# A layer of graph attention and FFN in fp32: the order of VectorE, TensorE and ScalarE at two places

## The chip, the cores and the metric

One core of a Trainium2 chip runs the whole program. The metric is the device time of one execution in microseconds (us), lower is better. The kernel before takes 391.48 us, the median of three runs (390.88 to 392.81).

## The reference, cut to what matters

```python
x = x + gnn(layernorm(x), edges)      # x: 384 x 1024, 12288 edges with types 1 to 4 (0 is read as 4)
x = x + ffn(layernorm(x))

def gnn(x, ...):
    q, k, v = x @ wq.T + bq, x @ wk.T + bk, x @ wv.T + bv
    q2, k2, v2 = q @ wiq.T + biq, k @ wik.T + bik, v @ wiv.T + biv     # 16 heads of 64
    w = softplus(edge_type_weights)                                    # 4 numbers
    mask = full((384, 384), -inf); mask[src, dst] = w[edge_type - 1]   # the last edge of a cell wins
    mask[i, i] = w[3] where it is still -inf
    scores = q2 @ k2.T / 8 + mask                                      # per head
    return (softmax(scores) @ v2) @ wo.T + bo
```

The FFN has ternary weights with scales, a gated first layer, two hidden layers with GELU and an output layer. The change doesn't touch it.

## The kernel before, in words

Every fp32 matrix product is made of three products of high and low parts (`w_hi`, `w_lo` and so on): ScalarE rounds a tile to its high part, VectorE or GpSimd takes the rest as the low part. Weights come in 72 units of 128 x 1024 through a ring of four buffers (`stage`). A unit that multiplies 384 nodes is 24 passes of TensorE ("by weight", L1191). The five engines are programmed by hand, each with its own list of instructions, and meet at semaphores; the order of those lists is what the change edits. SyncE and ScalarE issue DMAs on a queue of their own, GpSimd on a third.

The program runs through these stages: layernorm and transposes (to 20 us), values (units 0 to 15), queries and keys (units 16 to 31), attention over 8 pairs of heads (units 32 to 47, the second projections of keys and queries, in turn), output product (units 48 to 55), layernorm, FFN.

**Startup.** ScalarE's list begins with the DMA of the four edge weights (`etw`), that of the edge types, then Exp and Ln of the softplus (L508, L511), each with its table load, with the DMA of the edges' nodes (`turns_i`) between them. Only then comes the square root of the layernorm (`deviation`, L526), with another table load. VectorE's list begins with a wait for `etw` and two operations for the softplus (L771, L773), ahead of the statistics of the first 128 nodes. `w8`, the scaled edge weights, is made within the layernorm (L780, L785). GpSimd makes from them one value for each edge (`evalue`, L449 to L453).

**The mask.** For each group of three edge tiles VectorE finds the edges that no later edge of the tile overwrites (`compare`, `keep`), and writes their cells (`locate`, L851). GpSimd scatters the values of 90 edge tiles by indirect DMAs (L464) into three tables in DRAM, each tile after its cells. When all have landed it reads the tables back: the first 128 rows of all three (`over`, `over_last`, semaphore `mask_in[0]`, L468 and L469), then the other rows (`mask_in[1]`, three DMAs of L471). VectorE lays each table over `mask8`, with three predicated copies for each of the three row tiles (`lay_over(s)`, L1048).

**Start of attention.** TensorE has made the first keys, first queries and second keys (units 32 to 34). VectorE makes the low parts of the first keys and queries, with the low parts of three weight units between them (`split_ahead(8, 0)` to `(8, 2)`), and of the second keys (`keys_lo(1, 1)`). Then it lays over row tile 0, adds the mask to the scores of head 0 there and takes their maximum (`mask_scores(0, 0, 0)`, L985), and does row tile 1 and row tile 2 in the same way. A head's scores of a row tile are written by TensorE to bank 2 + s (`scores`, L1288); head 1 uses the same banks as head 0, so it waits for `mask_scores` of head 0 on that tile. Before, TensorE's list is: scores of head 0, the first 8 passes of the second queries (unit 35, `inner(U_AT + 3, ...)`), scores of head 1, the other 16 passes, 15 passes of the third keys, then the transposes of the probabilities of head 0 (`turn_probs`, L1301) and the product with the values (`weigh`, L1311).

In a pair, ScalarE's list is: the three exponentials of the odd head (L608), the high part of the next queries (L602), the high part of a weight unit (L515), the high parts of the even head's transposed probabilities (L614). VectorE's is `normalise` and the odd head's `mask_scores`, low parts of the queries, `probs_lo` (L1001).

**SyncE's list** at this point: a load of unit 41 into the ring (`load(9, 1)`), which waits until 38 low parts of weights are done (that is, for `split_ahead(8, 2)`), and behind it the two DMAs that copy the second keys' high and low parts to the other 64 partitions (`copy_keys(1, 1)`, L350 and L352). TensorE's scores of head 2 wait for both.

## Time and profile before

| what | value |
|---|---|
| median of three runs | 391.48 us |
| profiled execution | 393.1 us, of which the span is 391.3 us |
| TensorE busy | 363.8 us (93%) |
| VectorE busy | 301.7 us (77%) |
| ScalarE busy | 210.2 us (54%) |
| GpSimd busy | 192.3 us (49%) |
| chain that ended last | PE 69%, DVE 16%, ACT 6%, issue 6%, DMA 2% |

TensorE holds most of the chain that ended last. Where that chain leaves it, another engine sets the time: at the start (to 16.6 us), at the start of attention (172.6 to 182.2 us), and within each pair of heads after that.

### The profile page before, as it was taken

Reading aid. Unit: us, or ns where it says so; the run is one execution under the profiler, and the core shown is the slowest. Engines: PE = TensorE matmul, PEld = TensorE weight load, DVE = VectorE, ACT = ScalarE, POOL = GpSimd, SP = SyncE. Lnnn points to the kernel's source line nnn. Section 1 sums busy time; section 2 is a strip of 40 time slices with the busy share of each in tenths; the row PEclk is TensorE's granted clock in tenths of the full one; section 3 lists DMA queues with packets and bytes.
Section 4 is the critical chain, followed back from the end, with each engine's and each line's share of the span. In section 5 each row is a group of like instructions: output and inputs, shape, how many; then the busy total and the mean of one; then the engine's idle time right before and its main releaser. Section 6 shows DMA issues by size and latency. Waiting matters only on the chain.

```text
span 391.3 us, 6184 instructions
## 1 busy us (share of the span) xinstructions
PE 363.8 (93%) x1970; PEld 334.8 (86%) x1970; DVE 301.7 (77%) x824; ACT 210.2 (54%) x372; POOL 192.3 (49%) x176
## 2 busy tenths in 40 slices
PE   5599999999999999985999999999998998999896
PEld 5489998889999999984998898998876886898774
DVE  2897889868997994668497887876967798777737
ACT  3746343343334324434588688877875753864540
POOL 7656767666776757512234432442341100999200
PEclk9599999999999999997999999999999999899899
DMA  7946435444333333594831333314318342340004
GB/s 238 368 132 161 141 108 198 128 161 108 110 108 109 108 109 108 169 308 82 181 101 55 97 112 91 94 60 130 108 54 322 110 168 103 92 178 0 2 2 161
DMA packets 18717, 50.60 MB, mean 129 GB/s; under 512 B 5072, under 2 KB 6288, under 8 KB 18688
## 3 DMA queue, kind: packets, MB, share of 16 engines
q1 hardware_dynamic: 14432, 46.39, 36.3%
q0 software_dynamic: 3824, 3.39, 4.3%
q10 hardware_dynamic: 432, 0.44, 0.3%
q8 instruction: 17, 0.28, 0.3%
q14 instruction: 12, 0.10, 0.1%
HBM read 43.68 MB, written 3.39 MB: 120 GB/s over the span
## 4 chain that ended last, share of the span: by engine, by line
PE 69%; DVE 16%; ACT 6%; issue 6%; DMA 2%; DVEq 1%; ACTq 0%
PE bank L1191 31%; PE bank L1205 14%; PE bank L1423 10%; DVE prob L985 4%; PE bank L1311 4%; PE bank L1458 3%; PE bank L1288 2%; PE bank L1301 2%; DVE k_lo L965 2%; PE bank L1258 2%; DMA spx<-in_etw 2%; ACT q L602 1%; ACT prob L608 1%; DVE mask L1048 1%; DVE prob L996 1%
## 5 line engine op out<-in xcount | busy, mean ns | idle before, releaser
L464 POOL DMA_INDIRECT table<-evalue,cell x90 | 95.0, 1055 | 41.4 <-issue 21.1
L515 ACT ACTIVATE w_hi<-stage 128x1024 fp32r<-128x1024 f32 x56 | 59.1, 1057 | 18.2 <-PE bank L1205 17.8
L481 POOL TENSOR_TENSOR w_lo<-stage,w_hi 128x1024 fp32r<-128x1024 f32 x14 | 33.5, 2395 | 63.2 <-ACT w_hi L515 63.2
L1191 PE MATMUL bank<-xt_hi,w_hi 128*128 128x384 f32 x184 | 61.6, 335 | 0.0
L1191 PE MATMUL bank<-xt_hi,w_lo 128*128 128x384 f32 x184 | 61.5, 334 | 0.0
L1191 PE MATMUL bank<-xt_lo,w_hi 128*128 128x384 f32 x184 | 61.5, 334 | 0.0
L715 DVE TENSOR_TENSOR w_lo<-stage,w_hi 128x1024 fp32r<-128x1024 f32 x39 | 46.6, 1196 | 6.3 <-ACT w_hi L515 6.3
L555 ACT ACTIVATE qk_hi<-bank,col 128x384 fp32r<-128x384 f32 x24 | 14.0, 582 | 65.5 <-PE bank L1191 63.1
L1191 PE MATMUL bank<-qk_hi,w_lo 128*128 128x384 f32 x128 | 44.4, 347 | 0.0
L1191 PE MATMUL bank<-qk_hi,w_hi 128*128 128x384 f32 x128 | 44.3, 346 | 0.0
L1191 PE MATMUL bank<-qk_lo,w_hi 128*128 128x384 f32 x128 | 43.7, 341 | 0.0
L1001 DVE TENSOR_TENSOR pt_lo<-bank,pt_hi 128x384 fp32r<-128x384 f32 x48 | 24.4, 548 | 21.0 <-ACT pt_hi L614 21.0
L608 ACT ACTIVATE prob<-prob,negmax 128x384 f32<-128x384 f32 x48 | 29.2, 610 | 17.1 <-DVE negmax L985 16.9
L1191 PEld LDWEIGHTS bank<-xt_lo,w_hi 128*128 128x128 f32 x184 | 34.5, 188 | 0.0
L1191 PEld LDWEIGHTS bank<-xt_hi,w_hi 128*128 128x128 f32 x184 | 34.5, 188 | 0.0
L1191 PEld LDWEIGHTS bank<-xt_hi,w_lo 128*128 128x128 f32 x184 | 34.5, 188 | 0.0
L835 DVE SCALAR_TENSOR_TENSOR junk<-rows,codes,later 128x128 bf16<-128x128 f32 x90 | 26.8, 348 | 0.0
L892 DVE SCALAR_TENSOR_TENSOR qk_lo<-bank,col,qk_hi 128x384 fp32r<-128x384 f32 x24 | 14.8, 615 | 15.3 <-ACT qk_hi L555 15.3
L500 POOL TENSOR_TENSOR w_lo_b<-stage_b,w_hi_b 128x1024 fp32r<-128x1024 f32 x5 | 12.5, 2523 | 26.3 <-DVE xn L760 26.3
L985 DVE CUSTOM_DVE_ANT_0 prob<-bank,mask 128x384 f32<-128x384 f32 x48 | 24.7, 546 | 0.7 <-DVE mask L1048 0.7
L1191 PEld LDWEIGHTS bank<-qk_hi,w_hi 128*128 128x128 f32 x128 | 24.8, 194 | 0.0
L1191 PEld LDWEIGHTS bank<-qk_hi,w_lo 128*128 128x128 f32 x128 | 24.8, 194 | 0.0
(170 smaller groups left out, 896.5 us busy)
## 6 DMA issues: line engine op xcount, KB each, us to landing
stage<-in_weights SPq DMA_DIRECT2D x64, 512.0 KB, 3.4
stage_b<-in_weights SPq DMA_DIRECT2D x8, 512.0 KB, 5.0
table<-zeros SPq DMA_DIRECT2D x3, 576.0 KB, 12.2
xs<-in_x SPq DMA_DIRECT2D x3, 512.0 KB, 6.6
k_hi<-k_hi SPq DMA_DIRECT2D x8, 192.0 KB, 4.4
k_lo<-k_lo SPq DMA_DIRECT2D x8, 192.0 KB, 4.7
xs<-in_bo POOLq DMA_DIRECT2D x3, 512.0 KB, 7.1
out<-yt SPq DMA_DIRECT2D x6, 256.0 KB, 2.0
```

Source lines behind the costliest of these rows:

```text
L464: pool.indirect_dma_start(out=table, out_offset=bass.IndirectOffsetOnAxis(ap=cell[:, t:t + 1], axis=0), in_=evalue[:, t:t + 1], in_offset= ...
L481: pool.tensor_tensor(w_lo[:, slot], stage[:, slot], f32(w_hi[:, slot]), ALU.subtract).then_inc(lo_ready, 1)
L515: nc.scalar.activation(w_hi[:, slot], stage[:, slot], ACT.Copy).then_inc(hi_ready, 1)
L608: nc.scalar.activation(prob[:, hh, s], prob[:, hh, s], ACT.Exp, scale=-1.0, bias=negmax[:, hh, s:s + 1], accum_out=psums[:, hh, s:s + 1]). ...
L715: nc.vector.tensor_tensor(w_lo[:, slot], stage[:, slot], f32(w_hi[:, slot]), ALU.subtract).then_inc(lo_ready, 1)
L835: nc.vector.scalar_tensor_tensor(out=out_d, in0=rows[:, p % 2, TURNS * d:TURNS * to], scalar=codes[:, TURNS * t:TURNS * t + 1], in1=later[ ...
L985: nc.vector.tensor_tensor_reduce(prob[:, hh, s], bank[2 + s][:, 0:NODES], mask8[:, s], -SCALE, 3e38, ALU.add, ALU.min, negmax[:, hh, s:s + ...
L1001: nc.vector.tensor_tensor(pt_lo[:, m], bank[PROB_BANKS[hh][m]][:, 0:NODES], f32(pt_hi[:, m]), ALU.subtract).then_inc(pt_l, 1)
L1191: last = nc.tensor.matmul(dst[:, 0:NODES], wp[:, slot, w], ap[:, a0 + k], start=n == 0, stop=n == last_n)
L1205: last = nc.tensor.matmul(dst[:], ap[:, a0 + k, a], wp[:, slot, c], start=k == 0 and m == 0, stop=k == 2 * pairs - 1 and m == 2)
L1311: last = nc.tensor.matmul(bank[7][:, 0:NODES], v2[:, m, h], pt[:, m], start=m == 0 and n == 0, stop=m == NT - 1 and n == 1)
L1423: last = nc.tensor.matmul(dst[:, 0:NODES], hi[:, u % RING, columns(k)], acts[m][:, a0 + k], start=k == 0 and m == 0, stop=k == kt - 1 and ...
```

## The change

It has two parts.

At the startup, ScalarE issues the DMA of the nodes first, then types, then `etw`; Exp and Ln move behind the first layernorm and its transposes. On VectorE the two first operations of the softplus move behind the first low part of weights, ahead of the low parts of the transposed nodes; `w8` and the edge values move behind the first `locate`. GpSimd no longer makes the values: it prepares four masks of types (`is_type`) instead, and VectorE makes the values from them in four operations.

At the start of attention, VectorE lays over row tiles 0 and 1 first, masks the scores of tile 0, makes the low parts of the second keys, lays over tile 2, masks tiles 1 and 2, and only then makes the low part of unit 37 (`split_ahead(8, 2)`). TensorE computes all 24 passes of the second queries around the scores of head 0, ahead of the scores of head 1.

```diff
@@ gpsimd
+            pool.wait_ge(turns_in, 16)
+            pool.tensor_copy(turns[:], turns_i[:]).then_inc(e_ready, 1)
+            pool.wait_ge(e_ready, 3)
+            pool.tensor_scalar(codes[:], turns[:, 0], float(NODES), None, ALU.mult).then_inc(e_ready, 1)
             pool.wait_ge(types_in, 16)
             pool.tensor_copy(types[:], types_i[:]).then_inc(e_ready, 1)
...
-            pool.wait_ge(w8_ready, 2)
-            pool.tensor_scalar(evalue[:], place_of[:], 0.0, w8[:, 0:1], ALU.is_equal, ALU.mult).then_inc(values, 1)
-            for n in range(1, 4):
-                pool.tensor_scalar(epart[:], place_of[:], float(n), w8[:, n:n + 1], ALU.is_equal, ALU.mult).then_inc(values, 1)
-                pool.wait_ge(values, 2 * n)
-                pool.tensor_tensor(evalue[:], evalue[:], epart[:], ALU.add).then_inc(values, 1)
-                pool.wait_ge(values, 2 * n + 1)
+            pool.wait_ge(ends_ready, 1)
+            for n in range(4):
+                pool.tensor_scalar(is_type[:, n], place_of[:], float(n), None, ALU.is_equal).then_inc(e_ready, 1)
+            pool.tensor_copy(ends[:], turns[:, :, STILES * TURNS:ETILES * TURNS:TURNS]).then_inc(ends_ready, 1)
             pool.memset(mask8[:], -ABSENT).then_inc(absent_set, 1)
+            pool.wait_ge(values, 4)
@@ scalar
+            act.dma_start(turns_i[:], edge_turns).then_inc(turns_in, 16)
+            act.dma_start(types_i[:], edge_types).then_inc(types_in, 16)
             act.dma_start(spx[:, 0], etw.partition_broadcast(P)).then_inc(etw_in, 16)
-            act.dma_start(types_i[:], edge_types).then_inc(types_in, 16)
-            act.wait_ge(spx_ready, 2)
-            nc.scalar.activation(spx[:, 2], spx[:, 1], ACT.Exp).then_inc(sp_act, 1)
-            act.dma_start(turns_i[:], edge_turns).then_inc(turns_in, 16)
-            act.wait_ge(sp_act, 1)
-            nc.scalar.activation(spx[:, 3], spx[:, 2], ACT.Ln, bias=1.0).then_inc(sp_act, 1)
...
             layernorm(0)
             turned_hi(0)
+            act.wait_ge(spx_ready, 2)
+            nc.scalar.activation(spx[:, 2], spx[:, 1], ACT.Exp).then_inc(sp_act, 1)
+            act.wait_ge(sp_act, 1)
+            nc.scalar.activation(spx[:, 3], spx[:, 2], ACT.Ln, bias=1.0).then_inc(sp_act, 1)
             split_hi(2, 2, 1)
@@ vector
-            dve.wait_ge(etw_in, 16)
-            nc.vector.tensor_scalar(spx[:, 1], spx[:, 0], -1.0, None, ALU.mult).then_inc(spx_ready, 1)
...
             first_split_lo(0)
+            dve.wait_ge(etw_in, 16)
+            nc.vector.tensor_scalar(spx[:, 1], spx[:, 0], -1.0, None, ALU.mult).then_inc(spx_ready, 1)
+            dve.wait_ge(spx_ready, 1)
+            nc.vector.tensor_tensor(spx[:, 1], spx[:, 1], spx[:, 0], ALU.min).then_inc(spx_ready, 1)
             turned_lo(0)
...
             locate(0)
+            dve.wait_ge(sp_act, 2)
+
+            nc.vector.scalar_tensor_tensor(out=w8[:], in0=spx[:, 0], scalar=0.0, in1=spx[:, 3],
+                                           op0=ALU.max, op1=ALU.add).then_inc(w8_ready, 1)
+            dve.wait_ge(w8_ready, 1)
+            nc.vector.tensor_scalar(w8[:], w8[:], 8.0, LEAST, ALU.mult, ALU.max).then_inc(w8_ready, 1)
+            dve.wait_ge(w8_ready, 2)
+            nc.vector.tensor_scalar(evalue[:], is_type[:, 0], w8[:, 0:1], None, ALU.mult).then_inc(values, 1)
+            for n in range(1, 4):
+                dve.wait_ge(values, n)
+                nc.vector.scalar_tensor_tensor(out=evalue[:], in0=is_type[:, n], scalar=w8[:, n:n + 1], in1=evalue[:],
+                                               op0=ALU.mult, op1=ALU.add).then_inc(values, 1)
             first_split_lo(2)
...
             queries_lo(0, 0)
-            split_ahead(8, 2)
-            keys_lo(1, 1)
...
             lay_over(0)
+            dve.wait_ge(mask_in[1], 16 * TABLES)
+            lay_over(1)
             mask_scores(0, 0, 0)
-            dve.wait_ge(mask_in[1], 16 * TABLES)
-            for s in range(1, NT):
-                lay_over(s)
-                mask_scores(0, 0, s)
+            keys_lo(1, 1)
+            lay_over(2)
+            mask_scores(0, 0, 1)
+            mask_scores(0, 0, 2)
+            split_ahead(8, 2)
@@ tensor
+            inner(U_AT + 3, 1, (0, 8), q2_ready, 1)
             for s in range(NT):
                 scores(0, s)
+            inner(U_AT + 3, 1, (8, 24), q2_ready, 1)
             for j in range(pairs):
...
-                if j + 1 < pairs:
+                if 0 < j < pairs - 1:
                     inner(U_AT + 2 * j + 3, 1, (0, 8), q2_ready, j + 1)
-                else:
+                elif j:
                     fill(j, (), (), [(1, 0, both)])
...
-                if j + 1 < pairs:
+                if 0 < j < pairs - 1:
                     inner(U_AT + 2 * j + 3, 1, (8, 24), q2_ready, j + 1)
```

VectorE at the start of attention, before (`mask` is `mask8`; `w_lo` is `split_ahead(8, 2)`; L985 is `mask_scores`, of which a row with `negmax` alone is the end):

```order
L715 TENSOR_TENSOR w_lo<-stage,w_hi 128x1024 [waits hi_ready]
L965 SCALAR_TENSOR_TENSOR k_lo<-bank,col,k_hi 64x384 [waits k2_act] x2
L1048 COPY_PREDICATED mask_58<-over 128x384 [waits mask_in0,based]
L1048 COPY_PREDICATED mask_58<-over 128x384 [waits laid]
L1048 COPY_PREDICATED mask_58<-over_last 128x384 [waits laid]
L985 ISA prob,negmax<-bank,mask_58 128x384 [waits laid,s_done]
L985 ISA negmax 128x1
L1048 COPY_PREDICATED mask_58<-over 128x384 [waits laid,mask_in1]
L1048 COPY_PREDICATED mask_58<-over 128x384 [waits laid]
L1048 COPY_PREDICATED mask_58<-over_last 128x384 [waits laid]
L985 ISA prob,negmax<-bank,mask_58 128x384 [waits laid,s_done]
```

The same place now, from behind the low parts of the first queries and the lay-over of tile 0:

```order
L1046 COPY_PREDICATED mask_58<-over 128x384 [waits laid,mask_in1]
L1046 COPY_PREDICATED mask_58<-over 128x384 [waits laid]
L1046 COPY_PREDICATED mask_58<-over_last 128x384 [waits laid]
L985 ISA prob,negmax<-bank,mask_58 128x384 [waits laid,s_done]
L985 ISA negmax 128x1
L965 SCALAR_TENSOR_TENSOR k_lo<-bank,col,k_hi 64x384 [waits k2_act] x2
L1046 COPY_PREDICATED mask_58<-over 128x384 [waits laid] x2
L1046 COPY_PREDICATED mask_58<-over_last 128x384 [waits laid]
L985 ISA prob,negmax<-bank,mask_58 128x384 [waits laid,s_done]
L985 ISA negmax 128x1
L985 ISA prob,negmax<-bank,mask_58 128x384 [waits s_done]
L985 ISA negmax 128x1
```

The wait for `mask_in1` now stands ahead of the first `mask_scores`, the second keys' low part stands behind that one, and the low part of unit 37 stands behind all three.

ScalarE at the start, before (`sd` is the square root of the layernorm, `spx` the softplus):

```order
L505 DMA spx<-in_etw 128x4
L506 DMA types_i<-in_edge_types 128x96
L508 ACT_TABLE_LOAD
L508 ACTIVATE spx<-spx 128x4 [waits spx_ready]
L509 DMA turns_i<-in_edge_turns 128x768
L511 ACT_TABLE_LOAD
L511 ACTIVATE spx<-spx 128x4 [waits sp_act]
L526 ACT_TABLE_LOAD
L526 ACTIVATE sd<-ve 128x1 [waits ln_step0]
```

The same place now:

```order
L501 DMA turns_i<-in_edge_turns 128x768
L502 DMA types_i<-in_edge_types 128x96
L503 DMA spx<-in_etw 128x4
L518 ACT_TABLE_LOAD
L518 ACTIVATE sd<-ve 128x1 [waits ln_step0]
L527 ACTIVATE xn<-xs,shift,rstd 128x512 [waits ln_step0]
```

Two table loads and two activations left the place ahead of the square root; the 384 KB of `turns_i` are now the first DMA of this queue.

## Rows read from the trace of the kernel before

**Rows 1.** Chain of waits, start of the span (start us, us, what).

```profile
9.24 1.28 ACT L526
```

**Rows 2.** Timeline, startup (start, duration, engine, line, op, tiles, idle before).

```profile
7.23 1.28 DVE L724 BATCH_NORM_STATS2 stats<-xs 128x6 f32<-128x512 f32 x2
...
10.77 0.16 DVE L743 RECIPROCAL rstd<-sd 128x1 f32<-128x1 f32 x1 [1.32 <-ACT sd L526]
...
11.55 0.16 DVE L753 SCALAR_TENSOR_TENSOR shift<-mv,rstd 128x1 f32<-128x1 f32 x1
...
19.36 3.80 DVE L766 TENSOR_TENSOR xt_lo<-bank,xt_hi 128x384 fp32r<-128x384 f32 x8
```

**Rows 3.** Timeline of TensorE, start of attention.

```profile
172.25 0.34 PE L1191 MATMUL bank<-qk_hi,w_lo 128*128 128x384 f32 x1
...
182.21 0.69 PE L1288 MATMUL bank<-k_hi,q 128*128 128x384 f32 x1 [1.93 <-DVE negmax L985]
```

**Rows 4.** Timeline of VectorE, start of attention.

```profile
173.24 1.24 DVE L965 SCALAR_TENSOR_TENSOR k_lo<-bank,col,k_hi 64x384 fp32r<-64x384 f32 x2 [1.25 <-ACT k_hi L595]
...
176.49 0.56 DVE L985 CUSTOM_DVE_ANT_0 prob<-bank,mask 128x384 f32<-128x384 f32 x1 [0.22 <-DVE mask L1048]
...
176.97 1.22 DVE L1048 COPY_PREDICATED mask<-over 128x384 f32<-128x384 int32 x2
...
179.04 0.56 DVE L985 CUSTOM_DVE_ANT_0 prob<-bank,mask 128x384 f32<-128x384 f32 x1 [0.23 <-DVE mask L1048]
...
182.07 0.22 DVE L993 RECIPROCAL rsums<-psums 128x1 f32<-128x1 f32 x2
```

**Rows 5.** Stretches: busy us of PE, PEld, DVE, ACT, POOL, granted clock, DMA share, GB/s.

```profile
182.20:187.20 5.00, 4.99 (x16) 4.99 (x17) 4.10 (x18) 2.71 (x8) 2.72 (x3) 0.50 0.66 111
```

**Rows 6.** DMA issues at 0.5 to 1 us (KB each, us to landing).

```profile
xs<-in_x SPq DMA_DIRECT2D x1, 512.0 KB, 5.7
```

**Rows 7.** DMA queues at 174 to 176 us (packets, MB, share of 16 engines).

```profile
q1 hardware_dynamic: 186, 0.68, 86.3%
q0 software_dynamic: 45, 0.11, 15.6%
```

**Rows 8.** Timeline of GpSimd, scatters and mask reads.

```profile
33.67 0.96 POOL L464 DMA_INDIRECT table<-evalue,cell  x1 [2.14 <-DVE cell L851]
...
81.55 0.95 POOL L464 DMA_INDIRECT table<-evalue,cell  x1 [0.79 <-DVE cell L851]
...
166.94 0.71 POOL L471 DMA_DIRECT2D over_last<-table  x1
```

**Rows 9.** Timeline of VectorE, values stage.

```profile
30.03 0.62 DVE L892 SCALAR_TENSOR_TENSOR qk_lo<-bank,col,qk_hi 128x384 fp32r<-128x384 f32 x1 [0.62 <-ACT qk_hi L555]
...
33.23 0.16 DVE L851 TENSOR_TENSOR cell<-kept,spare 128x3 int32<-128x3 f32 x1
```

**Rows 10.** DMA issues at 166.9 to 167.5 us.

```profile
over_last<-table POOLq DMA_DIRECT2D x1, 384.0 KB, 9.3
```

**Rows 11.** Timeline of ScalarE, first pair of heads.

```profile
185.14 0.60 ACT L608 ACTIVATE prob<-prob,negmax 128x384 f32<-128x384 f32 x1
...
188.08 1.18 ACT L602 ACTIVATE q<-bank,col 64x384 fp32r<-64x384 f32 x2 [2.25 <-PE bank L1191]
...
190.90 1.26 ACT L614 ACTIVATE pt_hi<-bank 128x384 fp32r<-128x384 f32 x3 [0.56 <-PE bank L1301]
```

**Rows 12.** Chain of waits, first two pairs of heads.

```profile
192.40 1.19 PE bank L1311 x6
...
195.28 1.07 PE bank L1288 x6
...
206.44 0.50 ACT pt_hi L614
...
207.66 1.46 PE bank L1311 x6
```

**Rows 13.** DMA issues at 166.1 to 166.5 us.

```profile
k_lo<-k_lo SPq DMA_DIRECT2D x1, 192.0 KB, 7.2
```

More of the change, by code:

```diff
@@ L127, in gnn_ffn @@
         codes = place("codes", [P, ETILES * TURNS], F32, 4)
-        epart = place("epart", [P, ETILES], F32, 4)
         later = place("later", [P, PER_UNIT, TURNS, 32], BF16, 2)
@@ L150, in gnn_ffn @@
         node_i = place("node_i", [P, NODES], I32, 4)
+        at[0] = shared + NT * FEAT * 4
+        is_type = place("is_type", [P, 4, ETILES], F32, 4)
         at[0] = shared + (3 * 4 + 2 * NT) * NODES * 4
@@ L428, in _ @@
             pool.tensor_copy(node_no[:], node_i[:]).then_inc(ends_ready, 1)
+            pool.wait_ge(turns_in, 16)
+            pool.tensor_copy(turns[:], turns_i[:]).then_inc(e_ready, 1)
+            pool.wait_ge(e_ready, 3)
+            pool.tensor_scalar(codes[:], turns[:, 0], float(NODES), None, ALU.mult).then_inc(e_ready, 1)
             pool.wait_ge(types_in, 16)
             pool.tensor_copy(types[:], types_i[:]).then_inc(e_ready, 1)
-            pool.wait_ge(e_ready, 3)
+            pool.wait_ge(e_ready, 5)
+            pool.tensor_tensor(codes[:], codes[:], turns[:, 1], ALU.add).then_inc(e_ready, 1)
             pool.tensor_scalar(place_of[:], types[:], 0.0, 4.0, ALU.is_equal, ALU.mult).then_inc(e_ready, 1)
@@ L434, in _ @@
             pool.tensor_scalar(base[:], base[:], float(CELLS), None, ALU.mult).then_inc(e_ready, 1)
-            pool.wait_ge(e_ready, 6)
+            pool.wait_ge(e_ready, 9)
             pool.tensor_tensor(place_of[:], place_of[:], evalue[:], ALU.add).then_inc(e_ready, 1)
             pool.tensor_tensor(base[:], base[:], spare[:], ALU.subtract).then_inc(e_ready, 1)
-            pool.wait_ge(turns_in, 16)
-            pool.tensor_copy(turns[:], turns_i[:]).then_inc(e_ready, 1)
-            pool.wait_ge(e_ready, 9)
-            pool.tensor_copy(ends[:], turns[:, :, STILES * TURNS:ETILES * TURNS:TURNS]).then_inc(ends_ready, 1)
-            pool.tensor_scalar(codes[:], turns[:, 0], float(NODES), None, ALU.mult).then_inc(e_ready, 1)
-            pool.wait_ge(e_ready, 10)
-            pool.tensor_tensor(codes[:], codes[:], turns[:, 1], ALU.add).then_inc(e_ready, 1)
             pool.wait_ge(e_ready, 11)
             pool.tensor_tensor(eshift[:], codes[:, 0:ETILES * TURNS:TURNS], base[:], ALU.add).then_inc(e_ready, 1)
-            pool.wait_ge(w8_ready, 2)
-            pool.tensor_scalar(evalue[:], place_of[:], 0.0, w8[:, 0:1], ALU.is_equal, ALU.mult).then_inc(values, 1)
-            for n in range(1, 4):
-                pool.tensor_scalar(epart[:], place_of[:], float(n), w8[:, n:n + 1], ALU.is_equal, ALU.mult).then_inc(values, 1)
-                pool.wait_ge(values, 2 * n)
-                pool.tensor_tensor(evalue[:], evalue[:], epart[:], ALU.add).then_inc(values, 1)
-                pool.wait_ge(values, 2 * n + 1)
+            pool.wait_ge(ends_ready, 1)
+            for n in range(4):
+                pool.tensor_scalar(is_type[:, n], place_of[:], float(n), None, ALU.is_equal).then_inc(e_ready, 1)
+            pool.tensor_copy(ends[:], turns[:, :, STILES * TURNS:ETILES * TURNS:TURNS]).then_inc(ends_ready, 1)
             pool.memset(mask8[:], -ABSENT).then_inc(absent_set, 1)
+            pool.wait_ge(values, 4)
             pool.wait_ge(table_in, 16 * TABLES)
@@ L767, in turned_lo @@
                                             ALU.subtract).then_inc(act_lo, 1)
-            dve.wait_ge(etw_in, 16)
-            nc.vector.tensor_scalar(spx[:, 1], spx[:, 0], -1.0, None, ALU.mult).then_inc(spx_ready, 1)
-            dve.wait_ge(spx_ready, 1)
-            nc.vector.tensor_tensor(spx[:, 1], spx[:, 1], spx[:, 0], ALU.min).then_inc(spx_ready, 1)
             dve.wait_ge(x_sem[0], 16)
@@ L777, in _ @@
             variance(0, 0)
-            dve.wait_ge(sp_act, 2)
-            nc.vector.scalar_tensor_tensor(out=w8[:], in0=spx[:, 0], scalar=0.0, in1=spx[:, 3],
-                                           op0=ALU.max, op1=ALU.add).then_inc(w8_ready, 1)
-            inverse(0, 0, (0,))
-            dve.wait_ge(w8_ready, 1)
-            nc.vector.tensor_scalar(w8[:], w8[:], 8.0, LEAST, ALU.mult, ALU.max).then_inc(w8_ready, 1)
-            inverse(0, 0, range(1, 5))
+            inverse(0, 0, range(5))
             dve.wait_ge(x_sem[1], 16)
@@ L897, in _ @@
             dve.wait_ge(later_set, 2 * TURNS)
-            dve.wait_ge(e_ready, 12)
+            dve.wait_ge(e_ready, 16)
             dve.wait_ge(ends_ready, 2)
@@ L933, in _ @@
                     if b == 0:
-                        dve.wait_ge(values, 7)
+                        dve.wait_ge(values, 4)
                         dve.wait_ge(absent_set, 1)
```

## The prediction

> **What bounds the kernel now.** I read the chain of waits first, then the timelines of single engines where the chain leaves TensorE, then the DMA queues there. TensorE is 93% busy and holds 69% of the chain, so an edit pays only where TensorE waits. The change touches two such places. At the start TensorE waits for the normalised nodes. There ScalarE's third table load (9.24 to 10.52 us) stands in the chain [rows 1], because the softplus took ScalarE first: VectorE sat idle 1.32 us for the square root [rows 2]. At the start of attention TensorE ends its last full projection at 172.6 us and meets the last scores of head 1 only at 182.21, after three waits for VectorE, the last of 1.93 us [rows 3]. The two places are linked by GpSimd: its 90 scatters follow each other nearly without a gap from the second group of cells on, and the mask tables are read back behind the last.
>
> **The startup.** The first 128 nodes land at 0.82 + 5.7 = 6.5 us [rows 6]; VectorE began their statistics at 7.23, behind the softplus, and the reciprocal followed at 10.77 [rows 2]. Without the softplus: statistics 6.55 to 7.83, two small operations 0.4 (0.2 each, as the four steps from 10.77 to 11.55), the square root 0.2 with its table long loaded, reciprocal at about 8.55. Gain 2.2 us. Against it stand the 384 KB of `turns_i`, now issued beside the nodes. Two queues together moved 0.79 MB in 2 us elsewhere [rows 7], so these 0.39 MB cost the nodes between 0 and 1.0 us; I take 0.5, the middle, since no row shows two queues at work that early.
>
> The Trainium skill bears on that (Trainium Kernel Development and Optimization, Key Constraints): DMAs from SyncE, ScalarE and GpSimd all run on the same 16 engines and interleave, and a second issuer saves issue time alone. Rows 7 agree, two queues share the engines. By that rule the whole 1.0 us is lost and the startup gains 1.2 us instead of 1.7.
>
> On the way to the first product the two softplus operations now stand ahead of the low parts of the transposed nodes (19.36 before [rows 2]): 0.45 us. So TensorE starts about 1.25 us earlier. Behind it VectorE gets six operations for `w8` and the values ahead of `first_split_lo(2)`: 1.2 us at 0.2 each, at most 1.6 as four of them have 96 columns; I take 1.5. Exp, Ln and their two table loads stand on ScalarE between its transposed nodes and unit 2 (about 3 us). VectorE meets their end some 2 us later, so they cost nothing; without that cover they would delay the values by what is missing. GpSimd's `codes` and `is_type` are ready about 5 us before VectorE asks.
>
> What counts is when the second group of cells is known, for that restarts the scatters at 33.67 us [rows 8] after the cell at 33.23 [rows 9]. VectorE was 0.62 us idle before it [rows 9], which the six operations use up first: 1.25 - 1.5 + 0.62 = 0.4 us earlier. From there GpSimd paces itself, except at 81.55, where it waited 0.79 us for VectorE [rows 8], 0.3 of which is the gap before every scatter: the other 0.5 us follows TensorE's clockwork, which is 1 us earlier, so 0.4 of it goes. The mask tables are read 0.8 us earlier (bounds 1.6 and -0.2).
>
> **The start of attention.** The last table read was issued at 166.94 and landed 9.3 us later, at 176.2 us [rows 8, 10]. Call this landing M. Before, VectorE came to it at 176.97 [rows 4] and did not wait; now it stands ahead of all mask scores and VectorE, done with tile 0 by about 171, waits for it. M itself moves: 0.8 us by the scatters, and by the load of unit 41, which was issued ahead of the keys' copies in that time and now waits for `split_ahead(8, 2)`. In 174 to 176 us SyncE's queue moved 186 packets and GpSimd's only its last 45 [rows 7]. Without the load those 45 need about 1 us at the pace of all. I take 1.0 us (bounds 0 and 1.7). M = 176.2 - 0.8 - 1.0 = 174.4.
>
> From M, VectorE's list in durations of rows 4: lay-over of tile 1 up to the mask scores 2.07 (176.97 to 179.04), scores 0.48 (176.49 to 176.97), low keys 1.24, lay-over 2.07, two scores 0.96, the low part of unit 37 1.2 (L715's mean on the page): R = M + 8.0 is the next reciprocal, which was at 182.07. From R the pair is as before until ScalarE's third exponential ends at 185.74 (R + 3.7) [rows 11]. Then ScalarE waited 2.25 us for TensorE's second queries; now those are long done, and queries and weight unit follow at once, 2.25 us. The transposed probabilities begin at R + 5.95 and the product with the values 1.22 us later, as at 206.44 and 207.66 [rows 12]: M + 15.2. It takes 1.46 us, as in the second pair, not 1.19, so it ends at M + 16.65. Before it ended at 193.59. TensorE's share is hidden beneath: from M + 6.95 it has 15 passes, at the half clock 0.32 us each (16 matmuls in 5.0 us [rows 5]), and transposes, done by M + 13.7 against M + 13.95 when ScalarE turns to them. So the gain doesn't need the clock back, but has 0.3 us to spare there.
>
> Sum: 193.59 - (174.4 + 16.65) = 2.5 us, which all later pairs carry, for their lists are the same. The 1.25 us of the startup are not added: they are swallowed by the wait for M. I take 0.2 off for the keys' copy (last rival). 2.3 us from the profiled 393.1 gives 390.8, with a span of 389.0; the median of the runs is 1.6 us below that execution, so I forecast 391.48 - 2.3 = 389.2 us.
>
> **Rivals.**
> 1. M hardly moves: the scatters wait for their own DMAs many times, so 0.8 us can be lost on the way, and the table reads may not have been slowed by the load. For it: GpSimd's queue kept moving beside SyncE's [rows 7]. Then M = 175.7 to 176.4 and VectorE idles 4 us ahead of the second lay-over: gain 0.3 to 1.0 us, 390.8 us.
> 2. M moves more: the nodes are not delayed, the six operations cost 1.2, the read is freed of all 1.7. Scatters 1.6, M = 172.9: gain 4.0, 387.5 us. Against it: each needs its best bound.
> 3. Slower, the second keys. Their copies stand in SyncE's queue behind the load of unit 41, so they are issued at about M + 9 instead of 174 us, when GpSimd has just issued 1.5 MB of `bo` on its own queue. The slowest copy beside table reads took 7.2 us [rows 13]: M + 16.5, and the scores of head 2 need it at M + 18.3 (1.69 behind the product, from rows 12). From 9 us on TensorE waits; from 11.5 us on the gain is gone; at 14 us the loss is 2.4, 393.9 us. Against it: no copy took half that. The Trainium skill says how the queues share (DMA: Bandwidth & Descriptors, Queues, rings and completion order): each engine takes the queues in turn, a packet at a time. The trace shows two queues at work at once [rows 7] but not the turns. By that rule the load and copies (0.9 MB) pass with 0.9 MB of `bo`, 4.5 us at the rate of rows 7, and the copies come in time: the gain is 2.5 us instead of 2.3.
>
> **How the numbers follow.** Forecast (388.3 to 390.0) 0.56, rival 1 0.25, rival 2 0.12, rival 3 0.07. A measurement can tell about 0.5%, 2 us, from no change. Gains above that: four fifths of the forecast's chance and rival 2, 0.56; slower by it 0.05; between them 0.39. The range holds 8 of 10: 387.4, where rival 2 begins, to 391.3, rival 1 with the scatters at their late bound.
>
> **What would show it.** After: reciprocal of the layernorm near 9 us and transposed low parts near 18.1; the second scatter group restarting near 33.3; VectorE idle up to the fourth lay-over copy, until 174.4, released by a DMA; the product of head 0 with the values starting near 189.6, led by ScalarE; no wait for the copied keys. Wrong would be a product of head 0 at 191 or later, a TensorE wait for `k_lo` before head 2, or pairs longer than 15.5 us.

## The result, and the profile of the changed kernel

The changed kernel takes 388.63 us, the median of four runs (387.68 to 389.45), beside 392.14 us for the kernel before in the same job: a ratio of 0.988, with a 95% interval of 0.983 to 0.993. It is faster, and the time lies 0.6 us below the forecast of 389.2 us. The gain in this job is 3.5 us, where the forecast had 2.3. The profiled execution took 389.45 us with a span of 387.6 us, against 393.1 and 391.3 before.

Below, M is still the moment at which the last mask table has landed, R the next reciprocal on VectorE behind it, and the first product that of head 0 with the values. Lines of the changed kernel have moved a little: L460 scatters, L467 reads the last tables, L1046 lays over, L1192 is "by weight", L1289 the scores, L1312 the product.

The startup, on the timeline of VectorE (start, duration, engine, line, operation, tiles; in brackets the idle time before and what ended it):

```profile
5.51 1.29 DVE L720 BATCH_NORM_STATS2 stats<-xs 128x6 f32<-128x512 f32 x2 [5.51 <-DMA xs<-in_x]
...
7.50 0.16 DVE L739 RECIPROCAL rstd<-sd 128x1 f32<-128x1 f32 x1 [0.27 <-ACT sd L518]
...
15.93 1.49 DVE L762 TENSOR_TENSOR xt_lo<-bank,xt_hi 128x384 fp32r<-128x384 f32 x3
```

Against [rows 2] the reciprocal is 3.27 us earlier and the transposed low parts 3.43. The statistics are now released by the nodes' own landing, which is itself earlier; the DMAs issued first (KB each, us from issue to landing):

```profile
xs<-in_x SPq DMA_DIRECT2D x1, 512.0 KB, 4.7
turns_i<-in_edge_turns ACTq DMA_DIRECT2D x1, 384.0 KB, 4.8
```

The nodes took 4.7 us beside 384 KB of `turns_i`, and 5.7 before [rows 6], when the 2 KB of `etw` were first on ScalarE's queue instead. On GpSimd the second group of scatters restarts 2.58 us earlier than in [rows 8], but the last read of the tables is issued only 1.40 us earlier:

```profile
31.09 0.96 POOL L460 DMA_INDIRECT table<-evalue,cell  x1 [1.39 <-DVE cell L839]
...
165.54 0.74 POOL L467 DMA_DIRECT2D over_last<-table  x1
```

That read landed 8.0 us later (9.3 in [rows 10]), so M is 173.54 us instead of 176.2. The start of attention on VectorE, to be read against [rows 4]:

```profile
173.63 1.22 DVE L1046 COPY_PREDICATED mask<-over 128x384 f32<-128x384 int32 x2 [3.12 <-DMA over_last<-table]
...
175.69 0.56 DVE L985 CUSTOM_DVE_ANT_0 prob<-bank,mask 128x384 f32<-128x384 f32 x1 [0.22 <-DVE mask L1046]
...
176.18 1.24 DVE L965 SCALAR_TENSOR_TENSOR k_lo<-bank,col,k_hi 64x384 fp32r<-64x384 f32 x2
...
180.34 1.22 DVE L711 TENSOR_TENSOR w_lo<-stage,w_hi 128x1024 fp32r<-128x1024 f32 x1
181.48 0.22 DVE L993 RECIPROCAL rsums<-psums 128x1 f32<-128x1 f32 x2
```

VectorE now sits idle 3.12 us for the table, and the low parts that it could have made then (`k_lo`, `w_lo`) come behind it. On TensorE:

```profile
188.96 0.41 PE L1312 MATMUL bank<-pt_hi,v 128*128 128x384 f32 x1 [0.88 <-DVE pt_lo L1001]
...
192.85 0.45 PE L1289 MATMUL bank<-k_hi,q 128*128 128x384 f32 x1 [0.75 <-DMA k_lo<-k_lo]
```

The first product starts at 188.96 instead of 192.40 [rows 12], and a wait that was not there before stands behind it, for the copied second keys. The chain of waits as a whole (shares of the span) has turned over too. It was 69% PE before:

```profile
PE 27%; DMA 22%; DVE 18%; issue 12%; POOL 12%; ACT 5%; DVEq 1%; SPq 1%; ACTq 0%; POOLq 0%
```

Up to the start of attention the chain now runs through the scatters and the tables, not through TensorE. TensorE is no less busy for it (93% in both): it reaches the start of attention early and waits there.

**Where the 3.44 us to the first product come from.** M is 2.6 us earlier. VectorE came to the table 0.77 us after its landing (176.97 against 176.2), now 0.09 after it: 3.34 together. From that lay-over to R it takes 7.85 us instead of 5.10, as 2.8 us of other work now stand between: 0.59 is left (182.07 to 181.48). From R to the first product it takes 7.48 us instead of 10.33, since the second queries are done when ScalarE asks for them: 2.85. Sum 3.44. (The 192.40 is the chain's, and TensorE's timeline has 192.24 there: 0.16 us of the sum are the way of reading. The product ends 3.17 us earlier, 190.42 against 193.59.)

**What becomes of it.** The product takes 1.46 us instead of 1.19, and the wait for the copied keys costs 0.6: together they take 0.87 us back by the second pair (205.09 against 207.66 [rows 12]: 2.57). The wait is not in every execution: a second profile of the changed kernel, below, has none. By the last pair the gain is 3.06. The span shows 3.7: the other 0.6 us lie behind the last pair, where TensorE's granted clock was 0.83 in one stretch of the FFN before and 1.00 after (the columns are those of [rows 5]):

```profile
330.00:340.00 10.00, 8.31 (x42) 7.52 (x41) 8.30 (x19) 7.95 (x15) 7.20 (x4) 0.83 0.09 30
```

```profile
330.00:340.00 10.00, 9.13 (x50) 7.28 (x49) 7.64 (x13) 8.28 (x15) 10.00 (x5) 1.00 0.31 102
```

The first of these is the kernel before, the second the changed one. The change touches nothing there, and among the kernels below the time from the last pair to the end varies from 88.4 to 89.1 us without a pattern. That the clock makes the difference is not shown: the second profile of the changed kernel has 0.89 in this stretch, and 88.4 us. I don't count it to the change.

### The profile page after: what moved, and what is told of

The parts are those of the page before. It is cut to its first block, busy times and chain, and to the rows that moved or that the text cites. A ratio compares the mean times of both kernels' runs of the same rounds, so it can differ in the third digit from the quotient of the medians.

```text
span 387.6 us, 6185 instructions
## 1 busy us (share of the span) xinstructions
PE 361.3 (93%) x1970; PEld 331.5 (86%) x1970; DVE 302.5 (78%) x828; ACT 209.9 (54%) x372; POOL 191.6 (49%) x173
## 4 chain that ended last, share of the span: by engine, by line
PE 27%; DMA 22%; DVE 18%; issue 12%; POOL 12%; ACT 5%; DVEq 1%; SPq 1%; ACTq 0%; POOLq 0%
DMA table<-evalue,cell 15%; POOL table L460 11%; PE bank L1426 8%; PE bank L1206 6%; PE bank L1312 4%; DVE prob L985 3%; PE bank L1192 3%; PE bank L1461 3%; DMA k_lo<-k_lo 3%; DMA stage<-in_weights 2%; PE bank L1289 2%; DMA over_last<-table 2%; PE bank L1302 2%; DVE k_lo L965 1%; ACT prob L604 1%
## 5 line engine op out<-in xcount | busy, mean ns | idle before, releaser
L460 POOL DMA_INDIRECT table<-evalue,cell x90 | 96.1, 1068 | 45.2 <-issue 21.4
L1192 PE MATMUL bank<-xt_hi,w_hi 128*128 128x384 f32 x184 | 61.7, 335 | 0.0
L1192 PE MATMUL bank<-xt_hi,w_lo 128*128 128x384 f32 x184 | 61.5, 334 | 0.0
L1192 PE MATMUL bank<-xt_lo,w_hi 128*128 128x384 f32 x184 | 61.5, 334 | 0.0
L1192 PE MATMUL bank<-qk_hi,w_hi 128*128 128x384 f32 x128 | 44.3, 346 | 0.0
L1192 PE MATMUL bank<-qk_hi,w_lo 128*128 128x384 f32 x128 | 44.2, 345 | 0.0
L1192 PE MATMUL bank<-qk_lo,w_hi 128*128 128x384 f32 x128 | 43.8, 342 | 0.0
L1192 PEld LDWEIGHTS bank<-xt_hi,w_hi 128*128 128x128 f32 x184 | 34.5, 188 | 0.2 <-DVE w_lo L790 0.2
L1192 PEld LDWEIGHTS bank<-xt_lo,w_hi 128*128 128x128 f32 x184 | 34.5, 188 | 0.0
L1192 PEld LDWEIGHTS bank<-xt_hi,w_lo 128*128 128x128 f32 x184 | 34.5, 188 | 0.0
L985 DVE CUSTOM_DVE_ANT_0 prob<-bank,mask 128x384 f32<-128x384 f32 x48 | 24.7, 547 | 0.5 <-DVE mask L1046 0.4
L1192 PEld LDWEIGHTS bank<-qk_hi,w_hi 128*128 128x128 f32 x128 | 24.8, 194 | 0.0
L1192 PEld LDWEIGHTS bank<-qk_lo,w_hi 128*128 128x128 f32 x128 | 24.8, 193 | 0.0
## 6 DMA issues: line engine op xcount, KB each, us to landing
xs<-in_bo POOLq DMA_DIRECT2D x3, 512.0 KB, 10.5
```

What stands on the lines that cost most here:

```text
L460: pool.indirect_dma_start(out=table, out_offset=bass.IndirectOffsetOnAxis(ap=cell[:, t:t + 1], axis=0), in_=evalue[:, t:t + 1], in_offset= ...
L985: nc.vector.tensor_tensor_reduce(prob[:, hh, s], bank[2 + s][:, 0:NODES], mask8[:, s], -SCALE, 3e38, ALU.add, ALU.min, negmax[:, hh, s:s + ...
L1192: last = nc.tensor.matmul(dst[:, 0:NODES], wp[:, slot, w], ap[:, a0 + k], start=n == 0, stop=n == last_n)
```

## Experiments

Each ran on the same chip as the runs of the kernel before that it is compared with. Those runs are wide (390.98 to 397.09 us), so the kernels are also compared with each other and by the trace. A trace is one execution, and M moves from one to the next. The changed kernel, run again beside the second group:

> The changed kernel itself, unedited, on the same chip as the three others, for comparison. Every theory expects a ratio of 0.985 to 0.992 to the kernel before; mine, that the landing of the tables differs by 2 us and more from run to run, since the scatters wait for their own DMAs, and carries the time with it one to one; a rival, that the spread comes from TensorE's granted clock in the FFN.

389.04 us (388.54 to 389.61), ratio 0.988 [0.984, 0.993]; first product at 189.07, M 173.7. The result repeats, but for the wait for the copied keys. Here the copy took 9.5 us instead of 10.3, the scores of head 2 follow without a wait, and the first pair takes 15.50 us (189.07 to 204.57) instead of 16.13:

```profile
k_lo<-k_lo SPq DMA_DIRECT2D x1, 192.0 KB, 9.5
```

```profile
192.17 0.45 PE L1289 MATMUL bank<-k_hi,q 128*128 128x384 f32 x1
```

| kernel | last read issued, us | landing took | M | R | first product | median, us |
|---|---|---|---|---|---|---|
| before | 166.94 | 9.3 | 176.2 | 182.07 | 192.40 | 392.14 |
| changed | 165.54 | 8.0 | 173.5 | 181.48 | 188.96 | 388.63 |
| changed, again | 165.47 | 8.2 | 173.7 | 181.58 | 189.07 | 389.04 |
| startup alone | 165.70 | 10.7 | 176.4 | 181.47 | 192.07 | 390.04 |
| attention alone | 168.69 | 8.5 | 177.2 | 185.14 | 192.62 | 393.33 |
| copy ahead of load | 167.97 | 7.1 | 175.1 | 183.03 | 190.51 | 389.77 |
| TensorE's order of before | 163.71 | 10.5 | 174.2 | 182.17 | 190.61 | 390.14 |
| turns last | 168.34 | 5.7 | 174.0 | 181.93 | 189.43 | 389.81 |
| work ahead of tables | 165.85 | 7.6 | 173.4 | 179.62 | 187.20 | 387.21 |
| cover both waits | 165.80 | 8.7 | 174.5 | 179.65 | 186.96 | 387.02 |
| fewer scatters | 153.41 | 6.7 | 160.1 | 177.19 | 184.67 | 386.27 |

### Each part alone

The startup of the changed kernel with the order of before at the start of attention, on VectorE and TensorE:

```diff
+            split_ahead(8, 2)
+            keys_lo(1, 1)
...
-            dve.wait_ge(mask_in[1], 16 * TABLES)
-            lay_over(1)
             mask_scores(0, 0, 0)
-            keys_lo(1, 1)
...
+            dve.wait_ge(mask_in[1], 16 * TABLES)
+            for s in range(1, NT):
+                lay_over(s)
+                mask_scores(0, 0, s)
```

> The startup part of the change alone; VectorE's and TensorE's order at the start of attention is that of the kernel before. My theory: TensorE gains 3.3 us at the startup as in the changed kernel, but the scatters keep only 1.4 of it, so the tables land at 174.8 to 175.5 us. VectorE reaches the lay-over of tile 1 at about 173.7, waits up to 1.8 us for them, and the last mask scores end near 180.3 instead of 182.15: 1.9 us faster than before, 0.5%. Rival theory, the startup carries through whole: 3.3 us faster, 0.85%, and no wait for the tables.

390.04 us (388.63 to 393.05), ratio 0.991 [0.987, 0.995]. Its startup is the changed one to the hundredth (fourth scatter at 31.09), and the last read is issued at 165.70. Yet in the profiled run the table comes no earlier than before. SyncE's queue, VectorE and the landing of the read:

```profile
164.71 4.49 SPq L357 DMA_DIRECT2D stage<-in_weights  x2
170.68 0.47 SPq L351 DMA_DIRECT2D k_hi<-k_hi  x1
```

```profile
176.38 1.21 DVE L1048 COPY_PREDICATED mask<-over 128x384 f32<-128x384 int32 x2 [2.52 <-DMA over_last<-table]
```

```profile
over_last<-table POOLq DMA_DIRECT2D x1, 384.0 KB, 10.7
```

Here two loads stand beside the reads (x2 in 4.49 us), and the keys' copies follow. In the changed kernel the second load waits for the low part of unit 37 (x2 in 17.22 us in the same row), and the read issued at the same time took 8.0. Five of the last reads in the rows above were issued within 0.4 us of each other (165.47 to 165.85): this one took 10.7 us, the four without the second load beside them 7.6 to 8.7. So the load and the copies cost 2.0 to 3.1 us at that time of issue, not 1.0. From 171 to 175 us the DMA engines were busy all the time here (1.02 and 1.01 in two stretches of 2 us), and 0.61 and 0.00 in the changed kernel. The trace shows 0.33 us of gain at the first product and 1.5 in the span, 0.65 of it behind the last pair; by medians the kernel is 3.9 us below that of before on its chip (393.96). The profiled run, 391.66 us, is one of the slower of these ten; what the median has beyond its trace stays open.

Only the start of attention changed, startup as before (the diff above the other way, on the kernel before):

> The attention part alone, with the startup of the kernel before. My theory: the landing of the tables gates it and moves from 176.2 to about 175 us by the later load of unit 41 alone; the product of head 0 with the values starts 15.4 us behind it, near 190.4 instead of 192.40, and the late copy of the second keys takes 0.6 back: 1.4 us faster than before, 0.35%. Rival theory, the order itself is the gain and the tables don't matter: 3 us, 0.8%, as the whole change.

393.33 us (392.46 to 394.02), ratio 0.998 [0.995, 1.001]: no gain that the runs can tell from nothing. The fourth scatter stands at 33.67 as before, M came at 177.2, and VectorE waited 3.33 us for it. In these two profiles M is no earlier than before (176.4 and 177.2), with both parts it is by 2.6. That the parts need each other is not shown by that. With the attention part alone the last read was issued 1.75 us later than before (168.69), behind a list that up to there is the same, so its M holds the spread of the scatters too. By medians the parts alone give 3.9 and 0.6 us, and both together 4.8 in the other group of runs (389.04 against 393.84): that looks like a sum.

### Why the nodes landed earlier

The order of ScalarE's three first DMAs as before, all else as changed:

```diff
-            act.dma_start(turns_i[:], edge_turns).then_inc(turns_in, 16)
-            act.dma_start(types_i[:], edge_types).then_inc(types_in, 16)
             act.dma_start(spx[:, 0], etw.partition_broadcast(P)).then_inc(etw_in, 16)
+            act.dma_start(types_i[:], edge_types).then_inc(types_in, 16)
+            act.dma_start(turns_i[:], edge_turns).then_inc(turns_in, 16)
```

> The changed kernel with ScalarE's three startup DMAs in the order of before: the 2 KB broadcast of the edge weights first, then the types, then the 384 KB of the turns. In every profile so far with the turns first, the first 128 nodes landed 4.5 to 4.7 us after their issue, and in both with the broadcast first 5.5 and 5.7 us. Theory (the order of ScalarE's queue): the small broadcast ahead costs the nodes 1 us, so they land again at 0.82 + 5.6 = 6.4 us, the layernorm's reciprocal stands at 8.4 instead of 7.50, the fourth scatter at 32.1 instead of 31.09, and all that hangs on the scatters comes up to 1 us later: 390 us. Rival (the softplus): what went was ScalarE's or VectorE's early work, the order is nothing; nodes at 4.6 us after issue, reciprocal 7.5, fourth scatter 31.1, 389.0 us as the changed kernel. The trace decides, not the time.

```profile
xs<-in_x SPq DMA_DIRECT2D x1, 512.0 KB, 5.7
spx<-in_etw ACTq DMA_DIRECT2D x1, 2.0 KB, 5.9
```

```profile
6.55 1.29 DVE L720 BATCH_NORM_STATS2 stats<-xs 128x6 f32<-128x512 f32 x2 [6.55 <-DMA xs<-in_x]
...
8.54 0.16 DVE L739 RECIPROCAL rstd<-sd 128x1 f32<-128x1 f32 x1 [0.27 <-ACT sd L518]
```

The nodes again take 5.7 us and the reciprocal stands at 8.54, so the order decides: with the 2 KB broadcast of `etw` first and the 48 KB of types behind it, the nodes take 1.0 us longer than with the 384 KB first. The DMA engines' rate tells how (the last two columns are their busy share and GB/s; this kernel first, then the changed one):

```profile
3.80:4.80 1.00, 1.00 (x7) 1.00 (x6) 0.00 (x0) 0.00 (x0) 0.87 (x5) 1.00 0.57 136
```

```profile
3.80:4.80 1.00, 1.00 (x7) 1.00 (x6) 0.00 (x0) 0.00 (x0) 0.87 (x5) 1.00 1.03 408
```

The kernel before has 0.55 and 128 there. Its `turns_i` went out only at 7.35 us, behind the nodes' landing, so it isn't their place further back that slows the nodes. Which of the two small DMAs ahead does it, and what the 384 KB alone cost the nodes, no run shows. In the three profiles with the broadcast first the nodes took 5.5 to 5.7 us, in the eight with the turns first 4.5 to 4.7. The end is less clear. The fourth scatter was 0.85 us later, the last read 2.8 later, but it landed in 5.7 us, and M came 0.5 us late. 389.81 us (389.32 to 391.6), ratio 0.993 [0.990, 0.996]: 0.8 us above the changed kernel in another group of runs, no difference to rely on.

### TensorE's order

VectorE and startup as changed, TensorE's list of before:

```diff
-            inner(U_AT + 3, 1, (0, 8), q2_ready, 1)
             for s in range(NT):
                 scores(0, s)
-            inner(U_AT + 3, 1, (8, 24), q2_ready, 1)
...
-                if 0 < j < pairs - 1:
+                if j + 1 < pairs:
```

> The changed kernel with TensorE's order of the kernel before: the second queries behind the scores of head 1 again. My theory: TensorE then has 31 passes behind the last mask scores, 7.3 us as in the kernel before, and the product of head 0 starts near 18.2 us behind the landing of the tables instead of 15.4: 2.8 us slower than the changed kernel on the same chip. Rival theory: VectorE's and ScalarE's list sets that distance anyway: no difference.

390.14 us (387.28 to 390.77), ratio 0.990 [0.984, 0.995], 1.1 us above the changed kernel on the same chip. The first product starts at M + 16.4, 1.0 us later than the M + 15.4 of the changed kernel. So the second queries whole ahead are worth 1 us here, not the wait of 2.25 us in [rows 11], and 0.7 by the second pair (M + 31.6 against M + 30.9 in the second profile of the changed kernel). ScalarE's timeline shows why:

```profile
186.28 1.18 ACT L598 ACTIVATE q<-bank,col 64x384 fp32r<-64x384 f32 x2 [0.16 <-PE bank L1192]
187.48 1.06 ACT L507 ACTIVATE w_hi<-stage 128x1024 fp32r<-128x1024 f32 x1
189.10 1.25 ACT L610 ACTIVATE pt_hi<-bank 128x384 fp32r<-128x384 f32 x3 [0.56 <-PE bank L1302]
```

It waits 0.16 us for the queries and 0.56 for the transposes. VectorE's new list masks tiles 1 and 2 together ahead of the low part of unit 37, so TensorE gets to its remaining 16 passes 0.54 us ahead of R (181.63 against 182.17) instead of 0.94 behind it (183.01 against 182.07). That is 1.48 us sooner, of which that low part is 1.14. So most of the 2.25 us went by VectorE's order.

### The keys' copy

SyncE issues the copies ahead of the load of unit 41:

```diff
-            load(9, 1)
             copy_keys(1, 1)
+            load(9, 1)
```

> The changed kernel with one swap in SyncE's list: the copies of the second keys ahead of the load of unit 41. My theory: the copies are issued at about 176.5 us instead of 182, land before 184, TensorE's wait of 0.75 us for them ahead of head 2 goes, and the kernel is 0.5 us faster than the changed one, near 388.1. Rival theory: that wait lies beside VectorE and ScalarE and the loop takes it up by itself: 0.0 us.

The wait is gone: the copies are issued at 170.68 and 179.00, and no wait stands before the scores of head 2. The first pair takes 15.50 us (190.51 to 206.01) instead of 16.13 (188.96 to 205.09). So the wait cost 0.6 us where it arose. As the second profile of the changed kernel takes the same 15.50 us with the copies behind the load, the swap removes a risk and not a cost of every execution. The time can't tell: 389.77 us (387.26 to 391.41), ratio 0.989 [0.984, 0.994], as M came 1.6 us later in the profiled run, behind a read issued at 167.97.

### Work ahead of the wait

The changed kernel, but VectorE waits for the last tables only after the mask scores of tile 0 and the two low parts, which need none of them:

```diff
             lay_over(0)
-            dve.wait_ge(mask_in[1], 16 * TABLES)
-            lay_over(1)
             mask_scores(0, 0, 0)
             keys_lo(1, 1)
-            lay_over(2)
-            mask_scores(0, 0, 1)
-            mask_scores(0, 0, 2)
             split_ahead(8, 2)
+            dve.wait_ge(mask_in[1], 16 * TABLES)
+            for s in range(1, NT):
+                lay_over(s)
+                mask_scores(0, 0, s)
```

> The changed kernel with another order on VectorE: lay-over of tile 0, mask scores of tile 0, low part of the second keys, low part of unit 37, and only then the wait for the last tables, lay-over and mask scores of tile 1, then of tile 2. My theory: VectorE's 3.1 us of idle time ahead of the tables take up 2.9 us of work that stood behind them; the reciprocal comes 5.3 us behind the landing instead of 7.9, the keys' copies start near 174.5 us and nobody waits for them: 3 us faster than the changed kernel, near 385.6. Rival theory: TensorE is next, as 15 passes at the half clock and 9 transposes stand behind the last mask scores: at most 1.5 us.

```profile
172.25 1.24 DVE L965 SCALAR_TENSOR_TENSOR k_lo<-bank,col,k_hi 64x384 fp32r<-64x384 f32 x2
173.41 1.21 DVE L711 TENSOR_TENSOR w_lo<-stage,w_hi 128x1024 fp32r<-128x1024 f32 x1
174.54 1.21 DVE L1046 COPY_PREDICATED mask<-over 128x384 f32<-128x384 int32 x2
...
179.62 0.22 DVE L993 RECIPROCAL rsums<-psums 128x1 f32<-128x1 f32 x2
```

387.21 us (386.81 to 388.71), ratio 0.984 [0.979, 0.989]: 1.8 us below the changed kernel, which ran in the other group (before was at 393.96 here and 393.84 there). The low parts fill the time in which VectorE waited, so the lay-over at 174.54 has no wait in front of it, and R follows it by 5.08 us instead of 7.85. The first product starts at 187.20. The 3 us expected are not reached: VectorE comes to the lay-over 1.1 us behind the landing, and TensorE, which has no wait ahead of the product, is the next limit, as the rival had it. The copies of the keys go out at 175.0 and 175.5, and TensorE doesn't wait for them. The chain of waits is back on TensorE:

```profile
PE 70%; DVE 16%; issue 6%; ACT 6%; DMA 1%; DVEq 1%; ACTq 0%
```

With the low part of unit 37 ahead of the first lay-over too, to fill the wait there (2.44 us) as well, and the copies ahead of the load:

```diff
+            split_ahead(8, 2)
             dve.wait_ge(mask_in[0], 32)
             lay_over(0)
...
-            load(9, 1)
             copy_keys(1, 1)
+            load(9, 1)
```

> The order of the fourth experiment with the low part of unit 37 ahead of the first table wait too, where VectorE was idle for 2.4 us, and the keys' copies ahead of the load of unit 41 in SyncE's list, so that this load doesn't stand beside the table reads. My theory: 1.2 us of VectorE's list leaves the chain; where the tables land by 173.5 us the reciprocal comes at 178.4 instead of 179.6, so 1.1 us faster than the fourth experiment, near 4 us faster than the changed kernel. Where they land later, 5.1 us behind the landing. Rival theory: the landing takes it all, 0.0 to 0.3 us faster than the fourth experiment.

387.02 us (385.81 to 388.41), ratio 0.983 [0.979, 0.988]: the same as the one above, as the rival had it, and on the chip of the changed kernel (388.54 to 389.61), whose runs it doesn't overlap. VectorE came to the last tables earlier but M was 174.5, and it waited 1.06 us. Both versions are faster than the kernel before; that they are faster than the changed one is shown on one chip for the second, and rests on two chips for the first.

### If the tables were no bound

78 scatters instead of 90 (the values of the last 12 edge tiles are left out), and a wait for all cells ahead of the reads:

```diff
-            for t in range(STILES):
+            for t in range(78):
...
-                pool.wait_ge(landed, 16 * (STILES // TABLES))
+                pool.wait_ge(landed, 16 * (78 // TABLES))
+            pool.wait_ge(cells, STILES)
```

> The changed kernel with 78 of the 90 scatters (the values of 12 edge tiles are left out), so that the tables are read back as soon as the last cells are known, near 150 us, and land some 7 us before VectorE asks. My theory: the landing is the gate of the changed kernel; VectorE's list then runs from 167.2 us without the two waits of 4.6 us in all, the reciprocal comes near 177.1 instead of 181.5, and the kernel is 4.4 us faster than the changed one on the same chip. It also tells what the spread between runs is made of: with the gate open it should be half as wide. Rival theory, the gate is only the nearest of several waits: under 1.5 us.

386.27 us (385.54 to 386.65), ratio 0.981 [0.976, 0.985], 2.8 us below the changed kernel. The tables landed at 160.1, VectorE waited for none, and R came at 177.19, 4.4 us earlier than in the changed kernel on that chip (181.58). The first product started 4.4 us earlier too, at 184.67, but by the second pair the lead is 2.3 (202.29 against 204.57). TensorE's wait, its chain and its granted clock (the number before the last two) tell why:

```profile
184.67 0.66 PE L1313 MATMUL bank<-pt_hi,v 128*128 128x384 f32 x1 [3.22 <-DVE pt_lo L1002]
```

```profile
184.67 2.26 PE bank L1313 x6
186.93 1.92 PE bank L1303 x9
...
203.74 0.98 PE bank L1303 x9
```

```profile
182.00:184.00 2.00, 0.00 (x0) 0.86 1.04 310
184.00:190.00 6.00, 5.33 (x20) 0.50 1.06 248
```

TensorE had finished all it had and stood still for 3.22 us until 184.67; behind that the clock was 0.50, the lower of its two levels, for 6 us that lie on the chain. The product took 2.26 us instead of 1.46, the transposes 1.92 instead of 0.98. In the changed kernel TensorE's waits, of 1.73 and 3.00 us, come earlier (before 176.41 and 180.00), and the half clock falls into its passes, beneath VectorE's and ScalarE's work:

```profile
180.00:185.00 5.00, 5.00 (x16) 5.00 (x17) 4.74 (x18) 2.88 (x9) 2.96 (x3) 0.50 0.55 70
```

So the tables, if they cost nothing, would give another 2.8 us and not 4.4. The longer product and transposes alone, 0.80 and 0.94 us, are most of what is lost by the second pair (2.1). The first form above has 1.8 of them.

## Why the prediction was right, and where its steps missed

**The startup missed, by 2.2 us.** The reciprocal was forecast at about 9 us and the transposed low parts at 18.1; they came at 7.50 and 15.93. The step that failed is the price of `turns_i` beside the nodes: I took 0.5 us from two queues elsewhere [rows 7], and the nodes landed 1.0 us sooner. I had taken the 5.7 us of before for undisturbed; they were not, as the engines were only 0.55 to 0.65 busy there, behind the small DMAs that the change takes from the front of the queue. The bounds had excluded a gain without a reason. The Trainium skill has all queues run on the same 16 engines (Trainium Kernel Development and Optimization, Key Constraints). The trace agrees: with both queues at work the engines were 0.96 to 1.03 busy from 2.8 to 5.6 us. It was the working from that rule, a loss of 1.0 us against before, that the landing contradicts. The softplus pair, priced at 0.45, is not to be seen: from the reciprocal to the low parts it takes 8.43 us against 8.59.

**The values and the scatters.** The six operations took 1.65 us (23.01 to 24.66) for 1.5. The restart came 2.58 us earlier, not 0.4. That is the startup's error carried on: 3.43 - 1.65 + 0.62 = 2.4. At the last read 1.40 was left for the forecast 0.8: GpSimd waited 14.9 us in 20 of its scatters for earlier ones to land, 14.2 in 20 before, and the scatters themselves took 96.1 us against 95.0. Among kernels with the same startup and the same list of 90 scatters the read moves from 163.7 to 168.0 us. So about half was lost on the way, as rival 1 had it, though not by the waits alone.

**The load beside the reads** was priced at 1.0 us, bounds 0 and 1.7. The landing took 1.3 us less than before, and the startup alone puts the price at 2.0 to 3.1 us for a read issued that early. So M was 173.54 for the forecast 174.4. I had summed the two terms as if each stood alone. In the traces an earlier read takes longer even without the second load (10.5 us for one issued at 163.71, 5.7 at 168.34), so issue and landing are no separate terms; the times of the parts alone don't show it.

**From M to the first product** the working held: R at M + 7.9 (forecast 8.0), the product at M + 15.4 (15.2) and 1.46 us long. TensorE was ready in time at the half clock. That a later R is paid for by ScalarE's queries was the heart of the sum, and the account above shows it (0.59 and 2.85). But I had put the 2.25 us down to TensorE's order, and of them most come by VectorE's. What I did not see is that the list that I priced could be shortened: 2.8 of those 8.0 us needn't stand behind M.

**The keys' copy** was forecast without a wait, at 0.2 us of risk. The copy was issued 8.9 us behind M, as worked out, but took 10.3 us, not 7.2, beside 1.5 MB of `bo`, and 9.5 in the second profile. The wait was 0.75 us in the first and nothing in the second. The rule of the Trainium skill that the engines take the queues in turn, a packet at a time (DMA: Bandwidth & Descriptors, Queues, rings and completion order), gave copies in time by my working of 4.5 us. No run shows the turns; both landings contradict the 4.5.

**The sum** was 2.3 us; the trace has 2.57 at the second pair and 3.06 at the last. M's error of 0.9 us and the copy's of 0.55 had opposite signs, so that the total came out near is in part luck, with the steps at its start far off. Without the wait, in the second profile, the gain is 3.09 at the second pair (204.57) and 3.63 at the last (298.60). And the forecast counted from 391.48 us, where the kernel before took 392.14 with its fourth run. On rival 2: the startup and the load did come at or beyond their best bounds, but the scatters ate half, and the time stayed 1.1 us above it.

## What to carry to other kernels

A wait belongs behind all work on its engine that doesn't need what is waited for: moving it ahead of 2.8 us of such work cost 1.8 us of what this change could have given. Where two edits act on one landing, one on when it starts and the other on what stands beside it, run each alone before adding their gains, and take more than one profile of each: here one and the same list moved a read by 4.3 us, and one of two profiles of one kernel had a wait that the other had not. And when a wait on a matmul engine is moved, look at which work follows it, as that work may run at the half clock.

## What the runs showed of the hardware

- With a 2 KB broadcast and 48 KB of types first on ScalarE's queue, the nodes' 512 KB on SyncE's landed in 5.5 to 5.7 us; with 384 KB first in 4.5 to 4.7. From 3.8 to 4.8 us the engines moved 128 and 136 GB/s in two profiles of the first order, 408 in one of the second.
- The same 384 KB read of a table took from 5.7 to 10.7 us. With the new startup and no second load beside them, earlier reads landed more slowly, so that M moved less than the issue. In the seven rows of the table that have all 90 scatters too, they were issued between 163.71 and 168.34 us and landed between 173.4 and 175.1.
- Copies of 192 KB from SBUF to SBUF took 8.1 to 10.4 us beside 1.5 MB on GpSimd's queue (five profiles), and 4.8 and 5.2 where they went out ahead of it.
- The half clock follows the wait: 0.50 for 6 us behind 3.22 us without a matmul, in the kernel with fewer scatters, where 2.1 us were lost by the second pair. In the changed kernel it was 0.50 from 180 to 185 us and cost nothing: the first product waited another 0.88 us for VectorE behind it.
